# Graph layer on one core: features loaded in four pieces, row sums in the first stage, the cell's steps spread over blocks

## The diff under test

The transposed features are loaded in four pieces behind the head weights, and the first eight products with the head weights are issued ahead of what needs all of the features. The row sums of tiles 8 to 11 move from the attention loop and the stretch ahead of it into the first stage (ScalarE, after the sign tiles of blocks 9 to 12; their loads follow row block 11, and the square loads wait for them). Row sums 12 and 13 stand where 8 and 9 stood, 14 and 15 stay in the loop at blocks 4 and 9. Edge chunk 0 is finished ahead of the denominators; TensorE puts the denominators' products behind one gate of chunk 1 and the turn of the logarithm behind the first gate of chunk 2; VectorE takes the logarithm ahead of edge chunk 1; edge chunk 3 goes into attention blocks 2 to 4 on VectorE, with its four gate reads after the first exponential. The node cell's VectorE work, before in two lumps of two and six operations at blocks 7 and 9 of a chunk, goes one or two operations at a time to blocks 6, 7, 9, 10, 11 and 12; the row step moves from block 13 to 14, and the normalisation from the same block as `keep` to the one ahead. In the tail the shift of a finished group moves ahead of the statistics of the next piece. Waits on load counters are adapted.

```diff
-FRONT = 16
 CELLS = NC * HEADS
 CELL_LAG = 3
 LOOKAHEAD = 2
+FIRST_SUMS = [8, 9, 10, 11]
 EARLY_TILES = [4, 5, 6, 7, 0, 1, 2, 3]
-SUMS_AT = {10: 1, 11: 4, 12: 7, 13: 9, 14: 11, 15: 13}
+SUMS_AT = {14: 4, 15: 9}
+SQUARE_LOADS = 3
...
             uses.append((c - 1, "Tproj", first))
-        uses += [(c, "nH", first + 1), (c, "nR", first + 2), (c, "nI", first + 3), (c, "nZ", first + 4),
-                 (c, "Ttotal", first + 10)]
+        uses += [(c, "nH", first), (c, "nR", first + 2), (c, "nI", first + 3), (c, "nZ", first + 5),
...
+            x_blocks = t["x"].rearrange("(b p) f -> p b f", p=P)
+            sp.dma_start(gatW[:, :, :], t["gat_W"].rearrange("h k f -> k h f")).then_inc(S["gat_in"], 16)
+            sp.dma_start(xT[:, 0:BANK], t["xT"][:, 0:BANK]).then_inc(xT_in[0], 16)
             for dst, src in prep_loads:
                 sp.dma_start(dst, src).then_inc(S["prep_in"], 16)
-            x_blocks = t["x"].rearrange("(b p) f -> p b f", p=P)
-            sp.dma_start(xT[:, :], t["xT"]).then_inc(S["xT_in"], 16)
-            sp.dma_start(gatW[:, :, :], t["gat_W"].rearrange("h k f -> k h f")).then_inc(S["gat_in"], 16)
+            for c in range(1, NC):
+                sp.dma_start(xT[:, c * BANK:(c + 1) * BANK], t["xT"][:, c * BANK:(c + 1) * BANK]).then_inc(xT_in[c], 16)
             sp.dma_start(offdiag[:, :], t["offdiag"]).then_inc(S["offdiag_in"], 16)
             load(0, t["adjT"][0:P, :])
             sp.dma_start(x_nat[:, 0:TPC, :], x_blocks[:, 0:TPC, :]).then_inc(S["x_first"], 16)
...
                 load(row_slot(jb), t["adjT"][jb * P:(jb + 1) * P, :])
+                if jb == SLOTS + RING - 1:
+                    for n, i in enumerate(FIRST_SUMS):
+                        sp.wait_ge(S["mask_mm_done"], RING + n + 1)
+                        load(RING + n, t["adj"][i * P:(i + 1) * P, :])
...
             for g in range(BPG):
+                sp.wait_ge(S["first_sum"], g + 1)
                 load_square(RING + g, g, slice(0, BANK))
             for n, i in enumerate(EARLY_TILES):
                 if n < RING:
...
+            def gat_rows(j):
+                act.wait_ge(S["gat_mm"], j + 1)
+                bank = ps[:, 7 * (j % 2), 0:HEADS * P]
+                nc.scalar.activation(gat_x[:, j, :, :].rearrange("p h f -> p (h f)"), bank, ACT.Copy).then_inc(S["gat_out"], 1)
+            for j in range(TPC):
+                gat_rows(j)
             act.wait_ge(S["wa_mm"], 1)
             nc.scalar.activation(wa[:, 0:2 * HEADS].rearrange("p (s h) -> p s h", s=2),
                                  ps[:, 4, 0:6].rearrange("p (h s) -> p s h", s=2), ACT.Copy).then_inc(S["wa_ready"], 1)
-            def gat_rows(j):
-                act.wait_ge(S["gat_mm"], j + 1)
-                bank = ps[:, 7 * (j % 2) if j < FRONT else j % 2, 0:HEADS * P]
-                nc.scalar.activation(gat_x[:, j, :, :].rearrange("p h f -> p (h f)"), bank, ACT.Copy).then_inc(S["gat_out"], 1)
+            for j in range(TPC, 2 * TPC):
+                gat_rows(j)
...
+            for j in range(2 * TPC, NB):
                 gat_rows(j)
+            def column_sums(i, slot, out):
+                return nc.scalar.activation(out, ring[:, slot, :], ACT.Copy, accum_out=rowsum[:, bass.ds(i, 1)])
             for jb in range(NB):
                 act.wait_ge(S["diag_zeroed"], jb + 1)
                 nc.scalar.activation(sign[:, jb, :], ring[:, row_slot(jb), :], ACT.Sign,
                                      saturate=False).then_inc(S["sign_ready"], 1)
+                if 0 <= jb - SLOTS - 1 < RING:
+                    n = jb - SLOTS - 1
+                    act.wait_ge(loads[RING + n], 32)
+                    need(act, S["first_sum"], n)
+                    column_sums(FIRST_SUMS[n], RING + n, first_out).then_inc(S["first_sum"], 1)
...
             nc.scalar.activation(score_rows, ps[:, ROW_BANK, :], ACT.Copy).then_inc(S["rows_out"], 1)
             for c in range(EARLY, NC):
...
-                return nc.scalar.activation(out, ring[:, slot, :], ACT.Copy, accum_out=rowsum[:, bass.ds(i, 1)])
...
+            def edge_out(i, gates="RHIZ"):
                 need(act, S["edge_vec"], EDGE_OPS * (i - 1))
                 for n, g in enumerate("RHIZ"):
-                    act.wait_ge(S["edge_mm"], 4 * i + n + 1)
-                    gate(i % 2, 0, g, ps[:, EDGE_BANKS[g], :]).then_inc(S["edge_read"], 1)
+                    if g in gates:
+                        act.wait_ge(S["edge_mm"], 4 * i + n + 1)
+                        gate(i % 2, 0, g, ps[:, EDGE_BANKS[g], :]).then_inc(S["edge_read"], 1)
             def edge_candidate(i):
                 act.wait_ge(S["edge_vec"], EDGE_OPS * i + 2)
                 nc.scalar.activation(g_h[:, i % 2, :], g_r[:, i % 2, :], ACT.Tanh).then_inc(S["edge_cand"], 1)
-            early_sums(4, 6)
+            early_sums(4, 5)
             act.wait_ge(S["gate_ready"], 1)
             edge_out(0)
-            early_sums(6, 8)
+            edge_candidate(0)
+            early_sums(5, 8)
...
                         nc.scalar.activation(x1s[:, b, :], l1b[:, :], ACT.Copy,
                                              scale=r_chunk[:, b:b + 1]).then_inc(S["bias_ready"], 1)
-                edge_candidate(0)
-                sums_tile(8)
-                edge_out(1)
+                sums_tile(12)
+                sums_tile(13)
+                edge_out(1, "R")
                 log_exp(0)
+                edge_out(1, "H")
                 log_exp(1)
+                edge_out(1, "IZ")
+                lse_rows()
                 edge_candidate(1)
-                lse_rows()
                 edge_out(2)
                 edge_candidate(2)
-                edge_out(3)
-                edge_candidate(3)
-                for j in range(FRONT, NB):
-                    gat_rows(j)
-                sums_tile(9)
                 other_depths(0)
                 other_depths(1)
                 block_exp(0)
-                act.wait_ge(S["edge_vec"], EDGE_OPS * NC)
+                edge_out(3)
                 for b in range(NB * NC):
                     c, j = block_of(b)
                     if b + 1 < NB * NC:
                         block_exp(b + 1)
                     if b + LOOKAHEAD < NB * NC:
                         other_depths(b + LOOKAHEAD)
+                    if b == 3:
+                        edge_candidate(3)
+                    if b == NB:
+                        act.wait_ge(S["edge_vec"], EDGE_OPS * NC)
                     if c and j == 1:
...
-            def gated(c, k, ops):
+            edge_gated(0)
+            edge_mixed(0)
...
-            def mixed(c, k, z_read, z_count, ops):
-                base, cols = ops * c, bass.ds(c * BANK, BANK)
+            def mix_state(c, k, ops):
+                cols = bass.ds(c * BANK, BANK)
                 dve.wait_ge(S["cand_ready"], c + 1)
                 V.tensor_tensor(g_i[:, k, :], xT[:, cols], g_h[:, k, :], ALU.subtract).then_inc(S["cell_vec"], 1)
+                V.tensor_tensor(total[:, :], nsT[:, cols], g_h[:, k, :], ALU.add).then_inc(S["cell_vec"], 1)
+            def mix_update(c, k, z_read, z_count, ops):
+                base = ops * c
                 dve.wait_ge(z_read, z_count)
-                dve.wait_ge(S["cell_vec"], base + 3)
+                dve.wait_ge(S["cell_vec"], base + 4)
                 V.scalar_tensor_tensor(out=g_i[:, k, :], in0=g_z[:, k, :], scalar=1.0, in1=g_i[:, k, :], op0=ALU.add,
                                        op1=ALU.mult).then_inc(S["cell_vec"], 1)
-                V.tensor_tensor(total[:, :], nsT[:, cols], g_h[:, k, :], ALU.add).then_inc(S["cell_vec"], 1)
                 dve.wait_ge(S["cell_vec"], base + 5)
                 V.scalar_tensor_tensor(out=total[:, :], in0=g_i[:, k, :], scalar=0.5, in1=total[:, :], op0=ALU.mult,
...
                     residual(c, rows_of(c), cell_bank(c, "Ttotal"), cell_read_sem(c, "Ttotal"),
                              cell_index(c, "Ttotal") // 2 + 1, False)
-                edge_gated(0)
-                edge_mixed(0)
                 dve.wait_ge(S["level_split"], 1)
                 V.tensor_scalar(unsat, ps[:, LEVEL_BANK, :], LIMIT, None, ALU.is_lt).then_inc(S["unsat_ready"], 1)
                 dve.wait_ge(S["unsat_ready"], 1)
                 V.tensor_tensor(dens, ps[:, LEVEL_BANK, :], unsat, ALU.mult).then_inc(S["dens_ready"], 1)
-                edge_gated(1)
                 log_guess()
                 log_better()
+                edge_gated(1)
                 edge_mixed(1)
                 edge_gated(2)
                 edge_mixed(2)
-                edge_gated(3)
-                edge_mixed(3)
                 depths(0)
                 depths(1)
                 for b in range(NB * NC):
...
                         depths(b + LOOKAHEAD)
                     if j == 0 and c > 1:
                         norm_factors(c - 2, scale_chunk[:, :])
+                    if b == 2:
+                        edge_gated(3)
+                    if b == 4:
```

(125 more changed lines are left out.)

22 lines of the change are left out of this document (8 added, 14 removed).

## What the kernel has to compute

```python
h = x                                             # 2048 x 128
A = adj with its diagonal taken off;  d = diag(adj)
edge_output = gru(A @ h, h, edge weights)
for each of 3 heads:
    hW = h @ W;  hp = (A > 0) @ hW;  hm = (A < 0) @ hW
    e_plus  = leaky_relu([hp, hm] @ a);  e_minus = leaky_relu([hm, hp] @ a)
    att = softmax(where(A > 0, e_plus, where(A < 0, e_minus, -9e15)), axis=1)
    edge_support += (att * A) @ hW
node_output = gru(edge_support / 3, h, node weights)
x = layernorm(x + d * edge_output + d * node_output)

def gru(v, h, ...):   r, z = sigmoid(..), sigmoid(..);  n = tanh(i_n + r * h_n);  return (1 - z) * n + z * h

r = rowsum(adj + I) ** -0.5
x = layernorm(x + (r[:, None] * (adj + I) * r[None, :]) @ (x @ W1.T + b1))
```

## Where the time went without the edit

| | before |
|---|---|
| median of 3 runs, us | 417.05 (415.21 to 418.23) |
| profiled execution, us | 417.83 |
| its span, us | 416.0 |
| busy TensorE matmul, us | 376.3 (90%) |
| busy ScalarE, us | 275.6 (66%) |
| busy VectorE, us | 253.2 (61%) |
| busy GpSimd, us | 27.4 (7%) |
| chain that ended last | PE 60%, ACT 21%, DVE 9%, issue 7%, DMA 2% |
| mean granted TensorE clock | 0.967 |

### Profiler output for the unedited kernel

The page is one execution under the profiler, slowest core; times in us unless marked ns, Lnnn a source line. Parts: engine busy times, 40 slices in busy tenths (PEclk is TensorE's granted clock), DMA queues, the critical chain, the costliest instruction groups (busy, mean ns, idle before and its releaser), DMA issues.

```text
span 416.0 us, 3603 instructions
## 1 busy us (share of the span) xinstructions
PE 376.3 (90%) x1196; PEld 163.8 (39%) x1196; DVE 253.2 (61%) x477; ACT 275.6 (66%) x333; POOL 27.4 (7%) x31
## 2 busy tenths in 40 slices
PE   3999999997993799999978999969999999999990
PEld 1443333443441344333434444424444444444440
DVE  0515444052267998967677979798696666185054
ACT  1577555269647999999977899968997562311015
POOL 1000000100000000300000600002100002001011
PEclk9999999999998699999996999989999999999996
DMA  8999069998808544222550582313302327663003
GB/s 268 374 424 415 17 236 352 403 407 351 373 2 291 199 165 152 103 83 94 202 202 0 204 302 101 101 26 101 102 0 91 111 102 296 220 239 154 0 0 101
DMA packets 24765, 76.61 MB, mean 184 GB/s; under 512 B 2929, under 2 KB 9250, under 8 KB 18466
## 3 DMA queue, kind: packets, MB, share of 16 engines
q1 hardware_dynamic: 23586, 75.87, 48.9%
q10 hardware_dynamic: 1152, 0.43, 0.5%
HBM read 75.22 MB, written 1.07 MB: 183 GB/s over the span
## 4 chain that ended last, share of the span: by engine, by line
PE 60%; ACT 21%; DVE 9%; issue 7%; DMA 2%; SPq 0%; ACTq 0%; DVEq 0%
PE ps L1895 16%; PE ps L1936 13%; PE ps L1753 11%; ACT arena L821 8%; ACT arena L814 8%; PE ps L1808 3%; PE ps L1777 3%; PE ps L1866 3%; DVE arena L1350 2%; PE ps L1910 2%; PE ps L1829 2%; PE ps L1831 2%; DMA xT<-in_xT 2%; PE ps L1760 1%; PE ps L1912 1%
## 5 line engine op out<-in xcount | busy, mean ns | idle before, releaser
L1895 PE MATMUL ps<-arena 128*128 128x512 f32 x384 | 178.1, 614 | 17.1 <-DVE arena L1350 16.9
L1350 DVE TENSOR_TENSOR arena<-arena,ring 128x1536 f32<-128x1536 f32 x64 | 112.6, 1760 | 11.1 <-ACT arena L821 11.1
L1895 PEld LDWEIGHTS ps<-arena 128*128 128x128 f32 x384 | 73.9, 196 | 113.2 <-issue 94.7
L821 ACT ACTIVATE arena<-arena 128x1536 f32<-128x1536 f32 x64 | 94.5, 1478 | 18.2 <-DVE arena L1336 15.8
L814 ACT ACTIVATE arena<-arena,neg_depth 128x512 f32<-128x512 f32 x112 | 74.8, 709 | 9.4 <-PE ps L1895 9.2
L1936 PE MATMUL ps<-ring,supT 128*128 128x512 f32 x128 | 57.9, 592 | 0.0
L1336 DVE TENSOR_SCALAR arena<-arena,neg_depth 128x512 f32<-128x512 f32 x80 | 37.8, 490 | 17.4 <-PE ps L1895 17.3
L1753 PE MATMUL ps<-ring,x_nat 128*128 128x512 f32 x96 | 45.1, 608 | 0.0
L734 ACT ACTIVATE arena<-ring 128x2048 fp8e4<-128x2048 f32 x16 | 30.2, 1907 | 15.8 <-DVE ring L1127 15.8
L1130 DVE TENSOR_SCALAR arena<-ring 128x2048 bf16<-128x2048 f32 x16 | 19.6, 1227 | 29.7 <-PE ps L1764 29.6
L1936 PEld LDWEIGHTS ps<-ring,supT 128*128 128x128 f32 x128 | 23.8, 190 | 27.3 <-issue 27.3
(11 more groups left out here) (156 smaller groups left out, 269.0 us busy)
## 6 DMA issues: line engine op xcount, KB each, us to landing
ring<-in_adjT SPq DMA_DIRECT2D x48, 1024.0 KB, 5.8
ring<-in_adj SPq DMA_DIRECT2D x16, 1024.0 KB, 8.2
arena<-lse_rows SPq DMA_DIRECT2D x4, 768.0 KB, 6.3
xT<-in_xT SPq DMA_DIRECT2D x1, 1024.0 KB, 6.6
arena<-in_diag_row SPq DMA_DIRECT2D x4, 256.0 KB, 5.2
x_nat<-in_x SPq DMA_DIRECT2D x1, 768.0 KB, 14.9
out<-arena SPq DMA_DIRECT2D x1, 512.0 KB, 3.3
x_nat<-in_x SPq DMA_DIRECT2D x1, 256.0 KB, 9.6
```

The source lines that it names most:

```text
L821: nc.scalar.activation(weights[:, b % ESLOT, :, :], weights[:, b % ESLOT, :, :], ACT.Exp, scale=-1.0).then_inc(S["exp_block"], 1)
L1350: V.tensor_tensor(weights[:, e, :, :], weights[:, e, :, :], adj_block.unsqueeze(1).broadcast_to([P, HEADS, BANK]), ALU.mult).then_inc(S["w ...
L1895: last = mm(ps[:, acc_bank(c), :], gat_x[:, j, h, :], weights[:, j % ESLOT, h, :], start=j == 0 and h == 0, stop=j == NB - 1 and h == HEAD ...
```

## On the chip

New time over old: 0.963, so faster.

The kernel takes 401.87 us (median of 4 runs, 398.24 to 403.4) against 416.78 us before (median of 4, 415.21 to 418.23). The ratio is 0.963, with a 95% interval from 0.9553 to 0.9707: faster. The span of the profiled execution fell from 416.0 to 401.0 us.

The account below looks back on a forecast made before the run. TensorE was taken as nearly always busy, held up differently by stage. Gains of 3, 4, 4.5, 4.5, 3.5 and 0.5 us made 20; with 2 kept back, 417 less 18 gave 399 us, expected 391 to 408.

Parts of the forecast that it names:

- the largest term: Attention loop, chunks 1 and 2: spreading the cell ends TensorE's 3.66 us stall and half clock; 4.5 and 3.5 us gained.
- the start: Program start: with head weights and a quarter of the features first, TensorE begins near 5, not 8.55 us; 3 us gained.
- chunk 0 of the loop: First loop chunk: ScalarE, busy 58.25 of 60.30 us, loses four sums; VectorE becomes the limit near 55; 4.5 us gained.
- chunks 1 and 2: Attention loop: the spread cell hides almost wholly; 55.40 and 54.00 us come near 50.5, gaining 4.5 and 3.5 us.
- the stretch ahead of the loop: Before the loop: clamp starts about 5 us earlier, four gate reads cost about 1 us; 4 us gained.
- the last chunk and tail: End of kernel: last chunk already held by TensorE, tail gains perhaps 0.5 us.
- the 2 us kept back: Whole kernel: 2 us taken off the 20 us sum for stalls that only move.
- The step on the lump: Chunks 1 and 2: six cell operations in a lump stop TensorE 3.66 us, then six matmuls run at half clock.
- The way to the other side: Before the fourth chunk: late square loads behind four early sums idle TensorE; 421 us; slower by over 1%: 0.02.
- The added row sums: First stage: the row sums moved there fit beside TensorE; no size of their own given.

## Review

### Why the prediction held as a whole, and where its steps failed

The kernel went from 416.78 to 401.87 us; 399 us was forecast, with 391 to 408 as the range. The direction and the total were right, and so was the mechanism of the largest term, a stall of TensorE followed by a half clock. That the total came so near is in part luck. Of the five sums behind it, the start was forecast at 3 us gained and lost 2.1; chunk 0 of the loop at 4.5, and gave 0.9; chunks 1 and 2 at 8, and gave 11.9; the stretch ahead of the loop at 4, and gave 4.0; the last chunk and tail at 0.5, and gave 0.7. The five came to 20 us where 15 were measured; the misses, of 5.1 and 3.6 us too much and 3.9 too little, in part cancel, and the 2 us kept back cover two of the five that are left.

**Main cause.** 11.9 of the 15.0 us by which the traced span shrank came from blocks 17 to 48 of the attention loop (54.9 to 48.3 us and 54.4 to 49.1 us), and from the new places of the node cell there: with these alone in the kernel before, it took 407.16 us against 415.89, and the same blocks 49.2 and 49.1 us. Before, VectorE came to the cell at block 9, waited 1.92 us for the candidate, a tanh that ScalarE had behind work for later blocks, and then did six operations at one go; TensorE stood for 3.66 us, and its granted clock was 0.50 over the next 5.24 us, that is 1.2 GHz, so that six matmuls took 5.41 us instead of about 2.8. The stall's granted clock, from the busy time by stretch of the kernel before (the second line is the stretch behind it; the columns are the stretch and its length, busy time of TensorE, its weight loads, VectorE, ScalarE and GpSimd, then granted clock, DMA share and GB/s):

```profile
215.86:219.52 3.66, 0.00 (x1) 0.00 (x1) 3.52 (x5) 0.16 (x1) 0.00 (x0) 0.78 0.43 179
219.52:224.76 5.24, 5.24 (x6) 2.06 (x7) 4.07 (x4) 4.19 (x4) 0.00 (x0) 0.50 0.00 0
```

By the Trainium skill ("TensorE: Matmul & The Clock Gate", Part 1) the throttled state is the default and activity releases it; the trace agrees in that the clock was at 0.50 behind the idle 3.66 us and at 1.00 again from 225 to 230 us, after TensorE had worked without a gap.

**The step on the lump, too narrow.** The forecast put the stall down to the six operations being in a lump, and took 8 us for chunks 1 and 2. The mechanism (stall, then half clock) was right. But with the lump put back alone in the changed kernel the time stayed at 401.95 us, with a stall of 1.28 us at full clock. With the lump and the late tanh both put back the time was 410.15 us and the stall 3.61 us: with the lump in place, it is the wait for the tanh that makes the stall long. Whether the late tanh alone, with the operations spread, would do as much wasn't run. And one line of ScalarE's order, the tanh at block 8 instead of 9, took 5.5 us off the kernel before (410.82 against 416.34 us), cutting the stall to 1.66 us at full clock. All new places of the cell together took off 8.7 us; the other 3 or so are not divided between the split operations and the gate products' new blocks. The wait of 1.92 us stood in the timeline, directly in front of the lump; it was passed over. The size was off because the chunks came down to 48.3 and 49.1 us, where 50.5 had been taken.

**The start, wrong sign.** The forecast had TensorE's large products begin near 5 instead of 8.55 us and kept 3 us of it. It began at 6.10 us, and yet the row blocks began 2.1 us later than before. Between the two there are new costs: ScalarE's table load of 1.28 us now stands in front of the first eviction, and 0.64 us of it shows as a wait of TensorE; the small products for the score weights, before done at 4.11 us while nothing else could run, now stand in the middle; and TensorE ran at half rate for longer: the 32 matmuls with the head weights take 684 ns on average instead of 554, 17.2 us of busy time instead of 13.3. The Trainium skill ("ScalarE: Activation LUTs", What ACT_TABLE_LOAD costs) gives 1283 ns for a table load, and the trace agrees with its 1.28 us. With the start put back as it was, the 32 matmuls took 13.3 us again, one traced span was 398.3 instead of 401.0 us, and the delay was carried from the first row block to the first product of the loop (133.21 instead of 135.79 us). The timed runs, 399.37 and 401.87 us, lean the same way but their intervals overlap. Which part of the new start made the half rate last longer isn't shown by a run of its own.

**Chunk 0, far too large.** The forecast read ScalarE's 58.25 of 60.30 us as a limit, had VectorE take over as the limit near 55, and took 4.5 us. That window was cut too late: it held the first four blocks of chunk 1. TensorE was busy for 58.52 us of it, so for more than ScalarE. From the first product to the end of block 16 the kernel before needs 48.9 us, of which TensorE is busy for 48.0, at a granted clock of 0.94. Little can be had there: 0.9 us were measured. With four row sums of the kernel before cut to one column, which leaves most of them out, ScalarE lost 5.4 us, the stretch 2.0 us and the kernel 0.9 us (415.01 against 415.89 us).

**Ahead of the loop, right in size, by another way.** 4 us were forecast, and 4.0 measured, between the first square and the first product. The idle time of TensorE in front of the loop's first product fell from 8.56 to 4.22 us (the kernel before, then the changed kernel):

```profile
137.29 15.85 PE L1895 MATMUL ps<-arena 128*128 128x512 f32 x30 [8.56 <-DVE arena L1350]
```

```profile
135.79 15.91 PE L1939 MATMUL ps<-arena 128*128 128x512 f32 x30 [4.22 <-ACT g_z L781]
```

The forecast had the first clamp about 5 us earlier. Counted from the first square, which itself came 2.5 us later, it is 4.4 us earlier; on the clock of the trace, 1.9 us (130.99 instead of 132.86 us). The denominators reach VectorE at 113.56 us instead of 113.59, so 2.6 us sooner counted from the first square, since edge chunk 0 no longer stands ahead of them. From there to the clamp it takes 17.4 instead of 19.3 us: edge chunk 3, five operations of 0.69 us, is out of the way, but two row sums on ScalarE, which itself stood idle for 4.61 us ahead of them, stand in front of the logarithm's first exponential, and VectorE waits 3.66 us for it. This is read from the timelines; none of these moves has a run of its own.

**The way to the other side.** Late square loads behind the early row sums were named as the strongest risk. It didn't come: the one wait of TensorE at the squares is of 0.37 us, for GpSimd's work on the first of them. The added row sums did fit beside TensorE: ScalarE's busy time in the row blocks grew from 30.7 to 38.2 us, the stretch by 0.4 us.

### What to carry to other kernels

A burst of side work on one engine holds up the others for the sum of the burst and of the wait that stands in front of it; look at the line that waits before moving the work, since ordering the producer one block earlier may bring more than splitting the burst (here 5.5 us from the producer alone; splitting on top of it, nothing that the timed runs show). A stall of TensorE can be paid twice, once as idle and once as half clock: here the stalls of 3.6 us were, and those of 1.3 and 1.7 us weren't, so that shortening one brought more than the idle time that it took away. Before a busy share is called a limit, cut the window at the blocks, and see how busy the next engine is.

### What the runs showed of the hardware that was not expected

- At the start of the program the granted clock reads 1.00, yet the matmuls run at about half rate: eight projections of one shape take 1.93 us at 8.55 us in the kernel before, and 1.07 us at 18.76 us in the changed one. The durations show it, the clock column doesn't (busy time by stretch, the kernel before and the changed one); that it is the clock, and nothing else that slows them, is inferred.

```profile
8.50:10.50 2.00, 1.95 (x9) 0.32 (x9) 0.00 (x0) 0.00 (x0) 0.00 (x0) 1.00 1.02 398
```

```profile
6.00:18.70 12.70, 11.96 (x22) 6.21 (x22) 0.00 (x0) 4.79 (x9) 0.19 (x1) 1.00 1.04 375
```

- Stalls of nearly the same length ended differently. Behind 3.61 us of idle time (lump and late tanh put back) the granted clock was 0.60 over 2.7 us, behind 3.41 us in the same execution it was 1.00. In the kernel before it was 0.50 over 5.24 us behind the first stall, and 0.64 over 4.3 us behind the second, of 3.65 us, so that the same six matmuls took 5.41 us and 4.37 us; in the kernel with short row sums, 4.54 and 4.51 us behind 3.66 us each. Behind 1.66 and 1.28 us it was 1.00. The second stall of the kernel before:

```profile
274.75 4.37 PE L1895 MATMUL ps<-arena 128*128 128x512 f32 x6 [3.65 <-DVE arena L1350]
```

```profile
274.70:279.00 4.30, 4.25 (x7) 1.66 (x8) 4.12 (x4) 3.78 (x4) 0.00 (x0) 0.64 0.03 10
```
